# Turning the routed rows by transposing transfers instead of TensorE and ScalarE

### What does this kernel compute?

```python
shared = jax.nn.silu(xt @ sg_w.T) * (xt @ su_w.T) @ sd_w.T
logits = xt @ router_w.T + routing_bias
probs = jax.nn.sigmoid(logits)
topk_p, topk_idx = jax.lax.top_k(probs, TOP_K)          # TOP_K = 2 of E = 8
...
routed = jnp.einsum('te,teh->th', w, y)
return (shared + routed).reshape(orig_shape)
```

### What was edited?

TensorE's transposes of the two halves and ScalarE's copies of them out of PSUM are gone. SyncE issues eight transposing transfers for each batch instead: four of the high half as soon as that is ready, and four of the low half, each of 128 rows and 256 columns of fp16, straight from `xw` to `xt`. They stand in SyncE's program at the slot of LOW. The loads of weights stand 28 slots later in it than before. The logits wait for all eight transfers, and the wait for PSUM bank 1 moves to the ranks.

```diff
--- before.py
+++ after.py
@@ -2107,7 +2107,7 @@
 EW = 2 * 3 * NW
 
 
-ROUTE = {"STAT": -22, "RSTD": -17, "APPLY": -10, "HIGH": -10, "LOW": 2, "TURN": (-9, 6), "XT": (-3, 12), "LG": 6, "LOGITS": 17, "SIG": 16,
+ROUTE = {"STAT": -22, "RSTD": -17, "APPLY": -10, "HIGH": -10, "LOW": 2, "LG": 6, "LOGITS": 17, "SIG": 16,
          "CHOOSE": 20, "RANK": 18, "SLOTS": 27, "SCAT": (28, 30, 33, 49, 49, 49, 50, 51)}
 ROUTE_PERIOD = 28
 SHARED = {"GU": (11, 12, 41, 45), "SQ": (22, 33, 48, 50), "H": (26, 42, 49, 56), "HH": (38, 47, 48, 62), "HL": (43, 50, 66, 70), "PROJ": (64, 66),
@@ -2115,6 +2115,7 @@
 SHARED_PERIOD = 42
 SPLIT = {"LOAD": (-105, -83, -71), "WHI": (-58, -42, -34), "WLO": (-42, -28, -19)}
 SPLIT_PERIOD = 35
+LOAD_LAG = 28
 FIRST = 6
 
 
@@ -2167,8 +2168,8 @@
         (rw_in, bias_in, w_hi, w_lo, rw_hi, rw_lo, consts, made) = (
             sem(n) for n in ("rw_in", "bias_in", "w_hi", "w_lo", "rw_hi", "rw_lo", "consts", "made"))
         w_in = [sem(f"w_in{n}") for n in range(3)]
-        (hi_ready, lo_ready, turned, xt_ready, lg_done, lg_ready, pr_ready) = (
-            sem(n) for n in ("hi_ready", "lo_ready", "turned", "xt_ready", "lg_done", "lg_ready", "pr_ready"))
+        (hi_ready, lo_ready, xt_in, lg_done, lg_ready, pr_ready) = (
+            sem(n) for n in ("hi_ready", "lo_ready", "xt_in", "lg_done", "lg_ready", "pr_ready"))
         (member_ready, rank_done, place_ready, slot_ready, step, gu_done, sg_ready, h_ready, hh_ready, hl_ready, dn_done, x_done) = (
             sem(n) for n in ("member_ready", "rank_done", "place_ready", "slot_ready", "step", "gu_done", "sg_ready", "h_ready", "hh_ready", "hl_ready",
                              "dn_done", "x_done"))
@@ -2224,9 +2225,21 @@
 
             sp.dma_start(w32[:], d["m_router"].rearrange("(c p) n -> p c n", p=P)).then_inc(rw_in, 16)
             sp.dma_start(bias[:], d["m_bias"].partition_broadcast(P)).then_inc(bias_in, 16)
+            def turn_x(b):
+                if b >= 4:
+                    sp.wait_ge(gu_done, NI * (b - 3))
+                    sp.wait_ge(lg_done, b - 3)
+                out = xt[:, b % 4].rearrange("p q (c t) -> p (q c) t", t=T)
+                for p, made_ in enumerate((hi_ready, lo_ready)):
+                    sp.wait_ge(made_, b + 1)
+                    for j in range(NJ):
+                        sp.dma_start_transpose(out[:, p * NC:(p + 1) * NC, j * P:(j + 1) * P], xw[:, b % 3, j, p * D:(p + 1) * D]).then_inc(xt_in, 16)
+
             for t in range(START, END):
-                for s, n in due(t, "LOAD"):
+                for s, n in due(t - LOAD_LAG, "LOAD"):
                     load_weights(s, n)
+                for b, _ in due(t, "LOW"):
+                    turn_x(b)
 
             sp.wait_ge(consts, 1)
             sp.dma_start(xs[PAD:PAD + P, :], padt[:]).then_inc(padded, 16)
@@ -2337,12 +2350,6 @@
                     act.wait_ge(scattered[b % 3], 16 * 2 * NJ * (b // 3))
                 act.activation(xw[:, b % 3, :, 0:D], norm.xn[:], ACT.Copy).then_inc(hi_ready, 1)
 
-            def x_turned(b, p):
-                act.wait_ge(turned, 2 * b + p + 1)
-                if b >= 4:
-                    act.wait_ge(gu_done, NI * (b - 3))
-                act.activation(xt[:, b % 4, p], half_bank(p), ACT.Copy).then_inc(xt_ready, 1)
-
             def sigmoid(b):
                 act.wait_ge(lg_ready, b + 1)
                 act.activation(pr[:], lg[:], ACT.Sigmoid).then_inc(pr_ready, 1)
@@ -2371,8 +2378,6 @@
                     high_hidden(b, i)
                 for b, _ in due(t, "HIGH"):
                     high(b)
-                for b, p in due(t, "XT"):
-                    x_turned(b, p)
                 for b, _ in due(t, "SIG"):
                     sigmoid(b)
                 for s, n in due(t, "WHI"):
@@ -2638,18 +2643,10 @@
             gate, up = (lambda p, n=n: sh[:, p, n, :].rearrange("p (c n) -> p c n", c=NC) for n in range(2))
             down = lambda p: sh[:, p, 2, :].rearrange("p (c n) -> p c n", c=NI)
 
-            def turn_x(b, p):
-                pe.wait_ge((hi_ready, lo_ready)[p], b + 1)
+            def logits(b):
+                pe.wait_ge(xt_in, 16 * 2 * NJ * (b + 1))
                 if b:
-                    pe.wait_ge((lg_ready, place_ready)[p], b)
-                for c in range(NC):
-                    for j in range(NJ):
-                        last = nc.tensor.transpose(half_bank(p)[:, c * T + j * P:c * T + (j + 1) * P],
-                                                   xw[:, b % 3, j, p * D + c * P:p * D + (c + 1) * P], ident16[:])
-                last.then_inc(turned, 1)
-
-            def logits(b):
-                pe.wait_ge(xt_ready, 2 * (b + 1))
+                    pe.wait_ge(lg_ready, b)
                 for j in range(NJ):
                     t = slice(j * P, (j + 1) * P)
                     last = product(nc, banks(r, 0)[:, j * E:(j + 1) * E],
@@ -2658,6 +2655,8 @@
 
             def ranks(b):
                 pe.wait_ge(member_ready, b + 1)
+                if b:
+                    pe.wait_ge(place_ready, b)
                 rank = banks(r, 1)[:, 0:(NJ + 1) * E]
                 m = member[:].rearrange("p j e -> p (j e)")
                 nc.tensor.matmul(rank, tri[:], m, start=True, stop=False)
@@ -2669,7 +2668,7 @@
                 n = b * NI + i
                 if n == 0:
                     pe.wait_ge(w_lo, 2)
-                    pe.wait_ge(xt_ready, 2)
+                    pe.wait_ge(xt_in, 16 * 2 * NJ)
                 elif n == FIRST * NI:
                     pe.wait_ge(bh_ready, NK - 1)
                 elif n == FIRST * NI + 1:
@@ -2699,8 +2698,6 @@
             pe.wait_ge(consts, 1)
             pe.wait_ge(rw_lo, 1)
             for t in range(START, END):
-                for b, p in due(t, "TURN"):
-                    turn_x(b, p)
                 for b, _ in due(t, "LG"):
                     logits(b)
                 for b, _ in due(t, "RANK"):
```

### What did one profiled run look like?

How to read it: one execution, slowest core, us unless ns; L and a number is a source line. 1 busy time by engine, 2 the same in 40 slices (tenths; PEclk the granted TensorE clock), 3 DMA queues, 4 the chain that set the end, 5 groups by cost and what they waited for, 6 DMA issues and landing times. The chain is left out here.

```text
span 2098.6 us, 34511 instructions
## 1 busy us (share of the span) xinstructions
PE 1635.3 (78%) x11482; PEld 807.2 (38%) x11498; DVE 1292.7 (62%) x3528; ACT 1060.7 (51%) x1463; POOL 979.1 (47%) x987
## 2 busy tenths in 40 slices
PE   4888888888778888267777776467765877899996
PEld 2222222222245456123333333344432444465664
DVE  2667777777158898246666665454527874455555
ACT  2367766666546698135555555245535652233331
POOL 3144545541347740446777776345524872222222
PEclk8589999999879999668888888689986988999999
DMA  5432343330040000333333330222214433677766
GB/s 104 66 58 51 53 64 67 62 51 2 1 129 1 1 1 1 54 52 52 52 52 52 52 52 14 73 47 54 58 23 150 135 132 92 130 139 141 136 127 256
DMA packets 228031, 148.80 MB, mean 71 GB/s; under 512 B 144796, under 2 KB 212508, under 8 KB 227708
## 3 DMA queue, kind: packets, MB, share of 16 engines
q1 hardware_dynamic: 211156, 127.78, 31.1%
q0 software_dynamic: 6480, 18.23, 2.5%
q10 hardware_dynamic: 10224, 0.59, 0.4%
HBM read 69.94 MB, written 47.55 MB: 56 GB/s over the span
## 5 line engine op out<-in xcount | busy, mean ns | idle before, releaser
L653 ACT ACTIVATE at_pexp<-ps 128x1024 f32<-128x1024 f32 (+3 forms) x480 | 385.4, 825 | 198.9 <-PE ps L890 197.8
L714 DVE TENSOR_REDUCE at_mx<-ps 128x1 f32<-128x512 f32 x512 | 324.1, 684 | 139.7 <-PE ps L897 137.7
L897 PE MATMUL ps<-at_ks,at_qs 48*128 48x512 f16 (+3 forms) x1024 | 288.0, 356 | 91.5 <-DVE at_mx L714 42.3
L890 PE MATMUL ps<-at_qs,at_ks 50*128 50x512 f16 (+4 forms) x1024 | 248.6, 340 | 28.8 <-DMA at_qs<-at_mhl 22.8
L950 PE MATMUL ps<-at_pexp,at_vaug 128*32 128x512 f32 (+4 forms) x2048 | 222.6, 528 | 15.1 <-issue 11.5
L161 PE MATMUL ps<-mo_wall,mo_xw 128*128 x852 | 197.5, 382 | 12.5 <-DMA mo_xw<-mo_xs 10.1
L2322 POOL DMA_INDIRECT mo_yd<-mo_xn,mo_idu x71 | 68.1, 959 | 240.1 <-DVE mo_xn L2583 232.7
L716 DVE CUSTOM_DVE_ANT_0 at_junk<-ps,at_lmask 128x192 bf16<-128x192 f32 x384 | 115.3, 352 | 78.7 <-PE ps L897 78.0
L897 PEld LDWEIGHTS ps<-at_ks,at_qs 48*128 48x128 f16 x1024 | 75.2, 97 | 205.5 <-DVE at_mx L714 121.7
L890 PEld LDWEIGHTS ps<-at_qs,at_ks 50*128 50x128 f16 x1024 | 69.9, 97 | 175.0 <-issue 87.9
L161 PEld LDWEIGHTS ps<-mo_wall,mo_xw 128*128 128x128 f16 x852 | 82.9, 98 | 103.1 <-issue 18.9
(11 more groups left out here) (392 smaller groups left out, 3653.4 us busy)
## 6 DMA issues: line engine op xcount, KB each, us to landing
at_qs<-at_scratch SPq DMA_DIRECT2D x96, 128.0 KB, 6.7
at_ks<-at_scratch SPq DMA_DIRECT2D x96, 128.0 KB, 7.3
at_scratch<-at_qkh SPq DMA_DIRECT2D x64, 128.0 KB, 1.8
at_scratch<-at_qkl SPq DMA_DIRECT2D x64, 128.0 KB, 1.8
mo_wall<-mo_yd SPq DMA_DIRECT2D x16, 512.0 KB, 10.9
x_qs<-x_queries SPq DMA_DIRECT2D x48, 128.0 KB
mo_stage<-in_m_gate SPq DMA_DIRECT2D x9, 512.0 KB, 3.5
mo_stage<-in_m_up SPq DMA_DIRECT2D x9, 512.0 KB, 3.6
```

Of the source, the lines that this page charges most:

```text
L653: last = act.activation(columns(pexp[:, U % 2, hh], at, n, stride, width), columns(banks(r, ST[S % 2], 2), at, n, stride, width), ACT.Exp, ...
L714: last = ve.reduce_max(out, score, AX.X)
L890: return nc.tensor.matmul(banks(r, ST[(b * K + k) % 2], 2)[:, piece.at:piece.at + piece.n], ks[rows, b % 2, h // 2, piece.idx * P:(piece.i ...
L897: return nc.tensor.matmul(banks(r, MX[i % 2])[:, piece.at:piece.at + piece.n], qs[rows, (n // 2) % 2, h // 2, piece.idx * P:(piece.idx + 1 ...
```

### How long did it take before?

| | |
|---|---|
| median of 3 | 2093.7 us |
| profiled execution, its own time | 2100.66 us |
| its span in the profile | 2098.6 us |
| mean granted clock of TensorE | 0.891 |
| PE busy | 1635.3 us (78%) |
| DVE busy | 1292.7 us (62%) |
| ACT busy | 1060.7 us (51%) |
| POOL busy | 979.1 us (47%) |

### Did it help?

Slower: a run takes 1.5% more time than it did.

The changed kernel takes 2131.2 us (median of 4, 2124.3 to 2138.0) against 2093.6 us before. The ratio is 1.0151 with a 95% interval of 1.0116 to 1.0186. Run a second time, beside the kernel before on another chip, it takes 2132.9 against 2103.7 us: ratio 1.0136, interval 1.0113 to 1.0158.

A forecast was written before the change was run, and what follows sets the result against it. The prediction took the bound to be a loop through VectorE's program order in the routing stage, where no engine is full. It summed 2093.7 + 14 (2 us x 7 batches) + 5 (first batch) to about 2112 us, range 2086 to 2134.

The forecast's parts named there:

- A transfer of 256 columns holds the queue about 1.2 us: SyncE's queue, routing stage: 1.2 us assumed for 256 columns, from 1.19 read with 512 and 1.29 with 1024.
- The way out that the prediction priced: Routing stage: a 256-column transfer holds the queue only 0.6 us, low half takes 4.8 us, kernel near 2083; faster 0.18.
- Four low transfers lie in the loop: Low half to logits, each batch: 4 x 1.2 + 2.4 = 7.2 us, against 3.9 before, 3.3 more.
- the 2 us forecast: Routing loop, per batch: 3.3 us more, about 1.3 given back, leaving 2 us; over 7 batches 14 us.
- The four high ones can mostly go early: Routing stage: the high half's four transfers mostly go early, so only the four low ones count, 7.2 us.
- Freed ScalarE and TensorE time: Routing loop: with the removed waits of the copies, it gives back about 1.3 of the 3.3 us more.
- The base of 3.9 us: Kernel before, one batch: low half ends at 1659.1, logits follow at 1663.05, so 3.9 us.
- The first batch, 7 us of which 5 count: First batch: eight transfers in a row land near 1602.8 against 1595.9, 7 us later; 5 counted.
- The weight loads cost under 2 us: Loads of weights on SyncE's queue: they keep enough lead and cost under 2 us.
- Block stage untouched: Blocks after the routing stage: the change does not touch them; no term in the sum.

### Why was the prediction right in direction and half the size?

The forecast was slower, 2112 us; measured were 2131.2. The bound was read rightly: a loop through VectorE's program order, in which only the way from the low half to the logits is touched. The main cause of the slowdown is that TensorE now waits at the logits for a row of transposing transfers on SyncE's queue: each holds the queue 1.247 us, and the last lands 2.4 to 2.8 us after its start. From low half to logits the eight batches took 86.0 us in sum against 56.5, and the routing stage 191.1 against 163.7. With all these transfers kept but TensorE's wait for them gone, that part took 56.4 us and the stage 170.3.

- **A transfer of 256 columns holds the queue about 1.2 us, as one of 512 or 1024 does: right.** It was 1.247, and with 512 columns 1.267. The way out that the prediction priced, 0.6 us each and 2083 us in the end, did not come.
- **Four low transfers lie in the loop, 7.2 us from the low half to the logits: right where the high ones had gone.** In the third batch the low half ended at 1648.03 and the logits began at 1654.24, 6.2 us. In the three batches where this held, the time on VectorE grew by 1.8, 2.3 and 1.8 us, about the 2 us forecast. The price of the way itself was one hold too high: the starts lie 1.29 us apart and the landing counts from the start of the last, so it is 3 x 1.29 + 2.4. The prediction read 2.8 us for the landing and put 2.4 into its sum without a reason; 2.4 is what the new transfers took (median, in the run with the high ones moved ahead), which is luck.
- **"The four high ones can mostly go early": wrong, and the costliest miss.** Weights are loaded in the same queue, and the load in front waits for VectorE to have emptied the buffer, which happens just before the low half. Such a load, of gate weights in three batches and of up weights in one, made the high transfers start late in four of eight batches, and in the first batch the high half itself was made just before the low half. These five took 10.5 to 13.2 us from low half to logits where the others took 8.3. With the high ones moved ahead of the loads the stage fell from 191.1 to 179.8 us, 2123.7 us in all. With four transfers of both halves instead of eight it fell to 177.1.
- **Freed ScalarE and TensorE time gives back 1.3 us a batch, 9 us: mis-sized.** From the logits to the next low half the seven gaps shrank from 71.1 to 67.9 us, 0.5 us each. That part is mostly VectorE's own work, which was busy for 57 of the 71 us.
- **The base of 3.9 us from low half to logits came from one batch: near the mean by luck.** Before, the eight batches took 2.2 to 8.1 us, 4.5 on average; the changed kernel took 6.2 to 11.1, 8.6 on average. A single pass of a loop whose passes differ so much is a poor term.
- **The first batch, 7 us of which 5 count: right in kind.** Low half to logits grew there from 5.3 to 12.9 on VectorE, by 7.5 us. The wait before it also left TensorE idle 31.6 us at once, where it had been 19.4; its granted clock over the 40 us from the first low half on was 0.60 of full speed, near its lower level of 1.2 GHz, against 0.76 before. Its next 48 products, 24 of the logits and 24 of the shared expert, then took 8.8 us in the chain, not 7.3.
- **The weight loads cost under 2 us: wrong.** With all transfers kept and TensorE's wait for them gone, 6.6 us of the stage's loss stayed. Two new waits of ScalarE for `m_down` (7.24 and 5.27 us) go with it: these loads were issued 9.4 and 7.9 us after their buffer was free, right behind a row of transfers, and arrived 4.0 and 4.2 us after the issue, as before the change. So it is the place in the queue and hardly the added traffic. With the high half alone moved to transfers, one such load kept ScalarE waiting 8.18 us and made the first batch 6.7 us longer. In the changed kernel ScalarE's waits for `m_down` came to 23.8 us against 10.5, yet outside low half to logits its stage did not grow; what they cost beside the longer wait is not shown.
- **Block stage untouched: right**, 343.9 us against 344.1.

The transfers were priced from rows of this kernel. The Trainium skill, "Advanced Engine Details and Errata", section "X-Bar Transpose (TRN2)", says that "TRN2 transpose DMAs are as fast as regular DMAs". The traces here don't bear that out. For the landing no run moves the same bytes both ways; a transposing transfer of 64 KB took 2.4 us (median), and in the kernel before a plain store of 136 KB took 1.7 and a plain load of 512 KB 3.5 to 4.2. The hold on the queue is 1.247 us against 0.37 for the plain load, and that hold is what the loop paid for. The 37.6 us between the medians also hold some variation: run again beside the kernel before, the changed one was 29.2 us slower.

### What carries over to other kernels?

Work moved off busy engines onto a queue costs nothing only if the loop doesn't pass through it. Count the transfers between the last producer and the first reader: the holds of all but the last, plus the landing of the last from its start. Go through the queue's program line by line for what stands in front and what stands behind. Here a load with a wait of its own in front turned four transfers into as many as eight, and loads behind the row went out 8 to 9 us late. Where the hold doesn't depend on width, make few and wide transfers: four in place of eight took 14.0 us off the stage. The Trainium skill, "Perfetto Trace Analysis", section "DMA Optimizations", says that splitting transfers may let some start sooner where the DMA engines are mostly idle; these were busy 40 to 52% in the stage, and the finer split lost, as the queue's own time was the limit.

### What did the runs show that was not expected?

A transposing transfer holds SyncE's queue the same with 256 (1.247 us), 512 (1.267) and 1024 columns (1.25). A plain load issued right behind such a row of narrow transfers holds it 0.58 us where it was 0.37. And 64 more transfers, 4 MB of added traffic in the stage, changed the way from low half to logits not at all so long as TensorE did not wait for them (56.4 against 56.5 us).
